# Cross attention of the third layer: keys as the stationary operand, scores in columns

### What does this kernel compute?

```python
def _L2_xattn_ref(x, context, Wq, Wk, Wv, Wo):      # x 1x128x256, context 1x12544x256
    q = (x @ Wq).reshape(B, N, HEADS, DIM_HEAD)
    k = (context @ Wk).reshape(B, M, HEADS, DIM_HEAD)
    v = (context @ Wv).reshape(B, M, HEADS, DIM_HEAD)
    sim = jnp.einsum('bihd,bjhd->bhij', q, k) * SCALE
    attn = jax.nn.softmax(sim, axis=-1)
    out = jnp.einsum('bhij,bjhd->bihd', attn, v)
    out = out.reshape(B, N, INNER)
    return out @ Wo
...
x = x + _L2_xattn_ref(_layernorm(x, axis=-1), ctx_1024, ctx_1024, L2_xattn_Wq, ...)
```

### What was edited?

The keys become the stationary operand and the query the moving one, so that scores come out with 128 keys on the partitions and 128 tokens in the columns: the layout in which the values are weighed. A head goes in 14 units of 8 and 6 blocks in turn. VectorE keeps a running maximum over all blocks in a tile of 1024 columns; at the head's end that is reduced to one maximum for each of 128 key rows and token, turned on TensorE, reduced again, and spread back over the partitions by a product with ones. ScalarE copies the scores to `com.S`, VectorE adds the negative maximum there, ScalarE takes the exponential in place, TensorE weighs the values straight from `com.S`, and GpSimd adds the exponentials of all units into a tile of sums. The weighing of head h runs among the scores of head h + 1. Key banks, key tiles, score banks, weights and queries have two buffers each, and the values come in four slots of one unit.

New lines of the core (removed ones stand in the kernel above):

```diff
+    UNITS = 14
+    SLOTS = 4
+    def blocks_of(u):
+        return 8 if u % 2 == 0 else 6
+    def first_of(u):
+        return u // 2 * 14 + u % 2 * 8
+    def half_of(u):
+        return blocks_of(u) // 2 * P
...
+        keys = [spare[0][:, 0:512], ph.sb("keys", [P, 512])]
+        out_parts = spare[1][:, 0:P]
+        select = spare[1][:, P:P + VW]
+        wk_cur = [spare[1][:, n:n + P].rearrange("p (k e) -> p k e", k=KT) for n in (2 * P, 3 * P)]
+        q_cur = [ph.sb(f"q_cur{i}", [P, P]) for i in range(2)]
+        values = [ph.sb(f"values{j}", [P, 8, VW]) for j in range(SLOTS)]
+        tops, top = ph.sb("tops", [P, 1024]), ph.sb("top", [P, P])
+        sums, sum_of_blocks = [ph.sb(f"sums{i}", [P, 1024]) for i in range(2)], ph.sb("sum_of_blocks", [P, P])
+        largest, diagonal, minus = ph.sb("largest", [P, 1]), ph.sb("diagonal", [P, P]), ph.sb("minus", [P, P])
+        ones, inverse = ph.sb("ones", [P, P]), ph.sb("inverse", [P, 1])
+        scores_ps = [ph.ps(f"scores{i}", [P, 1024]) for i in range(2)]
+        keys_ps = [ph.ps(f"key_bank{i}", [P, 512]) for i in range(2)]
+        out_bank, misc = ph.ps("out", [P, 512]), ph.ps("misc", [P, 512])
+        out_ps = out_bank[:, 0:P]
...
+        def load_values(h, odd, u, first=False):
+            j = (odd * UNITS + u) % SLOTS
+            if not first:
+                hold(sp, held, weighed, h * UNITS + u + 1 - SLOTS)
+            sp.dma_start(values[j][:, 0:blocks_of(u), :],
+                         scr.v["v2"][bass.ds(h, 1), :, first_of(u):first_of(u) + blocks_of(u), :]
                          .rearrange("a p c e -> (a p) c e")).then_inc(v_loaded[j], 16)
...
+        def add(h, odd, u):
+            n = blocks_of(u) * P
+            hold(pool, held_by_pool, exp_done, h * UNITS + u + 1)
+            if u == 0:
+                nc.gpsimd.tensor_copy(sums[odd][:, 0:n], in_memory(u)).then_inc(added, 1)
+            else:
+                pool.wait_ge(added, h * UNITS + u)
+                nc.gpsimd.tensor_tensor(sums[odd][:, 0:n], sums[odd][:, 0:n], in_memory(u),
+                                        ALU.add).then_inc(added, 1)
+        def pool_head(h, odd, more=True, first=False):
+            if more:
+                pool.wait_ge(keys_full, (h + 1) * UNITS)
+                take_weights(h + 2, odd)
+                pool.wait_ge(scores_full, (h + 1) * UNITS)
+                take_query(h + 2, odd)
+            if not first:
+                pool.wait_ge(blocks_summed, h - 1)
+            for u in range(UNITS):
+                add(h, odd, u)
...
+        def key_product(h, odd, u, first=False):
+            if u == 0:
                 pe.wait_ge(wk_cur_ready, h + 1)
...
+            if not (first and u < 2):
+                pe.wait_ge(keys_copied, h * UNITS + u - 1)
+            n = half_of(u)
             for k in range(KT):
                 for half in range(2):
...
+                    c = u % 2 * 1024 + half * n
+                    last = nc.tensor.matmul(keys_ps[u % 2][half * VW:(half + 1) * VW, 0:n], wk_cur[odd][:, k, :],
+                                            ahead.piece[u // 2][:, k, c:c + n],
                                             start=(k == 0), stop=(k == KT - 1))
             last.then_inc(keys_full, 1)
...
+        def scores(h, odd, u, first=False):
+            if u == 0:
                 pe.wait_ge(q_cur_ready, h + 1)
...
+            pe.wait_ge(keys_copied, h * UNITS + u + 1)
+            if not (first and u < 2):
+                pe.wait_ge(stored, h * UNITS + u - 1)
+            for i in range(blocks_of(u) // 2):
+                for half in range(2):
+                    rows = slice(half * VW, (half + 1) * VW)
+                    c = half * 512 + i * P
+                    last = nc.tensor.matmul(scores_ps[u % 2][:, c:c + P], keys[u % 2][rows, i * P:(i + 1) * P],
+                                            q_cur[odd][rows, :], start=True, stop=True)
+            last.then_inc(scores_full, 1)
+        def weigh(pair, odd, u):
+            h = pair * 2 + odd
+            m = odd * UNITS + u
+            pe.wait_ge(v_loaded[m % SLOTS], (pair * (2 * UNITS // SLOTS) + m // SLOTS + 1) * 16)
+            if u == 0 and not (isinstance(h, int) and h == 0):
+                pe.wait_ge(parts_ready, h)
+            pe.wait_ge(exp_done, h * UNITS + u + 1)
+            for i in range(blocks_of(u)):
+                k = first_of(u) + i
                 row = k % 2 * VW
...
+                last = nc.tensor.matmul(out_ps[row:row + VW, :], values[m % SLOTS][:, i, :],
+                                        com.S[:, k * P:(k + 1) * P], start=(k < 2), stop=(k >= CH - 2))
             last.then_inc(weighed, 1)
...
+        def turn_top(h):
+            pe.wait_ge(top_ready, h + 1)
+            pe.wait_ge(out_taken, h)
+            nc.tensor.transpose(top_ps, top[:, :], com.ident[:, :]).then_inc(top_turned, 1)
+        def spread_largest(h):
+            pe.wait_ge(diagonal_ready, h + 1)
+            nc.tensor.matmul(minus_ps, ones[:, :], diagonal[:, :], start=True, stop=True).then_inc(minus_full, 1)
+        def sum_parts(h):
             pe.wait_ge(parts_ready, h + 1)
...
+            nc.tensor.matmul(sum_ps, out_parts[:, :], select[:, :], start=True, stop=True)
+            pe.wait_ge(blocks_summed, h + 1)
+            nc.tensor.matmul(total_ps, sum_of_blocks[:, :], ones[:, 0:1], start=True, stop=True).then_inc(summed, 1)
+        def tensor_head(pair, odd, first=False, second=False, last=False):
+            h = pair * 2 + odd
+            if last:
+                turn_top(h - 1)
+            for u in range(UNITS):
+                if u == 1 and not first:
+                    spread_largest(h - 1)
+                if u < 2 and not (first or second):
+                    weigh(pair - 1, odd, u + UNITS - 2)
+                elif u >= 2 and not first:
+                    weigh(pair - 1 + odd, 1 - odd, u - 2)
+                if not last:
+                    if u + 1 < UNITS:
+                        if first and u % 2 == 1:
+                            pe.wait_ge(ctx_loaded[(u + 1) // 2], 16)
+                        key_product(h, odd, u + 1, first)
+                    elif second is not None:
+                        key_product(h + 1, 1 - odd, 0)
+                    if u == 0 and not first:
+                        turn_top(h - 1)
+                    scores(h, odd, u, first)
+                if u == 3 and not (first or second):
+                    sum_parts(h - 2)
...
+        def take_max(h, u):
+            dve.wait_ge(scores_full, h * UNITS + u + 1)
+            if u == 0:
+                nc.vector.tensor_copy(tops[:, :], scores_ps[0][:, :]).then_inc(maxed, 1)
+            else:
+                dve.wait_ge(maxed, h * UNITS + u)
+                nc.vector.tensor_tensor(by_halves(tops[:, :], u), by_halves(scores_ps[u % 2][:, :], u),
+                                        by_halves(tops[:, :], u), ALU.max).then_inc(maxed, 1)
+        def top_of_blocks(h):
+            dve.wait_ge(maxed, (h + 1) * UNITS)
+            nc.vector.reduce_max(top[:, :], tops[:, :].rearrange("p (b t) -> p t b", t=P), AX).then_inc(top_ready, 1)
+        def take_largest(h):
+            dve.wait_ge(top_turned, h + 1)
+            nc.vector.reduce_max(largest[:, :], top_ps, AX).then_inc(largest_ready, 1)
+            dve.wait_ge(largest_ready, h + 1)
+            nc.vector.tensor_scalar(diagonal[:, :], com.ident[:, :], largest[:, 0:1], -1.0,
+                                    ALU.mult, ALU.mult).then_inc(diagonal_ready, 1)
+        def shift(h, u):
+            if u == 0:
+                dve.wait_ge(minus_ready, h + 1)
+            dve.wait_ge(stored, h * UNITS + u + 1)
+            part = in_memory(u).rearrange("p (b t) -> p b t", t=P)
+            nc.vector.tensor_tensor(part, part, minus[:, :].unsqueeze(1).to_broadcast([P, blocks_of(u), P]),
+                                    ALU.add).then_inc(shifted, 1)
+        def leave_parts(h):
+            dve.wait_ge(weighed, (h + 1) * UNITS)
             nc.vector.tensor_copy(out_parts[:, :], out_ps).then_inc(parts_ready, 1)
+        def sum_of(h, odd):
+            dve.wait_ge(added, (h + 1) * UNITS)
+            nc.vector.reduce_sum(sum_of_blocks[:, :], sums[odd][:, :].rearrange("p (b t) -> p t b", t=P),
+                                 AX).then_inc(blocks_summed, 1)
+        def divide(h):
             dve.wait_ge(summed, h + 1)
+            nc.vector.reciprocal(inverse[:, :], total_ps).then_inc(inverse_ready, 1)
+            dve.wait_ge(inverse_ready, h + 1)
             nc.vector.tensor_scalar(att[:, bass.ds(h * VW, VW)], sum_ps, inverse[:, 0:1], None,
                                     ALU.mult).then_inc(out_taken, 1)
...
+        def vector_head(h, odd, first=False, second=False, last=False):
+            if not first:
+                take_largest(h - 1)
+            for u in range(UNITS):
+                if not last:
+                    take_max(h, u)
+                if not first:
```

(193 more changed lines are left out.)

91 lines of the change are left out of this document (20 added, 71 removed).

### What does the profiler show before the change?

How to read it: one execution, slowest core, us unless ns; L and a number is a source line. 1 busy time by engine, 2 the same in 40 slices (tenths; PEclk the granted TensorE clock), 3 DMA queues, 4 the chain that set the end, 5 groups by cost and what they waited for, 6 DMA issues and landing times. The chain is left out here.

```text
span 3259.2 us, 65496 instructions
## 1 busy us (share of the span) xinstructions
PE 3022.2 (93%) x23319; PEld 1909.9 (59%) x23319; DVE 1473.0 (45%) x4096; ACT 1469.7 (45%) x2522; POOL 230.1 (7%) x177
## 2 busy tenths in 40 slices
PE   8999999998797999998799999999999988999988
PEld 5555555556484666664455555555555675666678
DVE  3223232321526777765333333333333325888632
ACT  2332333333314788883244444444444432565621
POOL 2332313130000000000000000000000000000000
PEclk9999999999897999998999999999999987999979
DMA  6878787878249999965311111111111255656455
GB/s 222 285 259 255 252 253 253 253 241 277 96 144 365 363 363 373 359 258 188 136 40 59 40 59 40 59 59 40 59 55 44 78 167 152 153 148 154 117 185 188
DMA packets 301309, 577.84 MB, mean 177 GB/s; under 512 B 75569, under 2 KB 247425, under 8 KB 289921
## 3 DMA queue, kind: packets, MB, share of 16 engines
q1 hardware_dynamic: 301209, 576.58, 52.6%
HBM read 395.49 MB, written 181.05 MB: 177 GB/s over the span
## 5 line engine op out<-in xcount | busy, mean ns | idle before, releaser
L1762 DVE TENSOR_SCALAR_CACHE_REDUCE all_S<-l2x_scores 128x448 f32<-128x448 f32 x448 | 261.0, 620 | 413.9 <-PE l2x_scores L1678 413.9
L1826 ACT COPY early_nat_in<-l2x_key_bank 128x448 f32<-128x448 f32 x224 | 119.2, 532 | 485.1 <-PE l2x_key_bank L1665 483.7
L1665 PE MATMUL l2x_key_bank<-ahead_ctx,early_nat_out 128*64 128x448 f32 x1536 | 331.0, 552 | 0.0
L648 PE MATMUL prep_work<-prep_wv,prep_ctxT 128*128 128x512 f32 x688 | 300.3, 594 | 0.1
L1034 DVE CUSTOM_DVE_ANT_0 all_S<-l1x_scores,l1x_bias 128x448 f32<-128x448 f32 x448 | 261.7, 621 | 79.3 <-PE l1x_scores L946 70.4
L1270 DVE TENSOR_REDUCE l3x_rowmax<-l3x_scores 128x1 f32<-128x448 f32 x448 | 263.6, 622 | 39.5 <-PE l3x_scores L1190 38.0
L1345 ACT ACTIVATE l3x_pT<-l3x_turned 128x896 f32<-128x896 f32 x224 | 204.9, 917 | 164.4 <-PE l3x_turned L1198 161.3
L1701 PEld LDWEIGHTS l2x_out<-l2x_pT,l2x_v_half 128*64 128x64 f32 x3136 | 203.4, 137 | 96.8 <-issue 96.6
L1101 ACT ACTIVATE all_S<-all_S,l1x_negmax 128x896 f32<-128x896 f32 x224 | 232.8, 1042 | 50.4 <-DVE l1x_negmax L1047 34.5
L1841 ACT ACTIVATE all_S<-all_S,l2x_negmax 128x896 f32<-128x896 f32 x224 | 233.6, 1044 | 25.2 <-DVE l2x_total L1780 23.8
L1678 PE MATMUL l2x_scores<-early_nat_in,early_nat_out 64*128 64x448 f32 x896 | 229.1, 588 | 8.9 <-ACT early_nat_in L1826 8.2
(11 more groups left out here) (650 smaller groups left out, 4151.4 us busy)
## 6 DMA issues: line engine op xcount, KB each, us to landing
l1x_bias<-in_fside_Bx16xSxS_dram SPq DMA_DIRECT2D x112, 896.0 KB, 6.8
scratch_k<-prep_kparts SPq DMA_DIRECT2D x84, 672.0 KB, 3.3
l1x_k_half<-scratch_k SPq DMA_DIRECT2D x32, 1568.0 KB, 9.9
l2x_v_half<-scratch_v SPq DMA_DIRECT2D x32, 1568.0 KB, 6.3
keys_k<-scratch_k SPq DMA_DIRECT2D x32, 1176.0 KB, 7.3
scratch_k<-prep_kparts SPq DMA_DIRECT2D x56, 448.0 KB, 4.9
scratch_v<-prep_st_v SPq DMA_DIRECT2D x11, 2048.0 KB, 9.3
scratch_v<-prep_st_v SPq DMA_DIRECT2D x14, 1536.0 KB, 7.2
```

Source lines behind the costliest of these rows:

```text
L648: last = nc.tensor.matmul(w[:, h, :], ctxT[:, k, j * P:(j + 1) * P], wv2[:, k, h * 512:(h + 1) * 512], start=(k == 0), stop=(k == KT - 1))
L1665: last = nc.tensor.matmul(keys_ps[half * VW:(half + 1) * VW, 0:HB], wk_cur[:, k, :], ahead.piece[c // 2][:, k, cols], start=(k == 0), stop ...
L1762: nc.vector.tensor_scalar(com.S[:, b * HB:(b + 1) * HB], scores_ps[half][:, 0:HB], 1.0, -3.4e38, ALU.mult, ALU.max, accum_out=rowmax[:, b: ...
```

### How fast was the old version?

| | us |
|---|---|
| three timed runs, median | 3257.34 |
| lowest and highest | 3256.66 to 3260.52 |
| the profiled execution | 3260.9 |
| its span | 3259.2 |
| busy in the span: TensorE, VectorE, ScalarE, GpSimd | 3022.2, 1473.0, 1469.7, 230.1 |
| busy from 1900 to 2100 us, inside this stage: TensorE, VectorE, ScalarE, GpSimd | 197.49, 75.25, 94.14, 1.76 |

### Faster or slower?

The edit saved 4.9% of the run time.

The changed kernel takes 3096.32 us (median of four runs, 3094.20 to 3106.31), the kernel before 3257.0 us in the same comparison: a ratio of 0.9511 (95% interval 0.9500 to 0.9522), 160.7 us less.

What follows compares the result with a forecast made beforehand. TensorE was taken to stay the bound. 15 steady heads save 138 us, the first about 5, the last costs about 10 more: 3257 - 133 is about 3125 us, 8 times in 10 between 3065 and 3210.

Steps and rivals of the forecast that it cites:

- the transposes of the blocks: TensorE, per group of 7 blocks: the transposes take 0.98 us, of which about 0.9 goes when they are removed.
- The new loads of the scores: TensorE's scores: 64x128 loads of 184 ns run side by side in two row halves; 14 records take 1.05 to 1.3 us.
- The steady head: 15 steady heads: each falls from 62.2 us to 50 to 53.5, say 53, saving 9.2 each, 138 us.
- a short wait at the turn: Turn of the head: maximum, transpose, product and shift follow each other; the short wait is included in 53 us per head.
- The other engines: VectorE, GpSimd and ScalarE in a steady head: all stay under 53 us, so TensorE stays the bound.
- VectorE's sum: VectorE per head: two passes per group, about 1.1 us each, make 31 us, plus about 4 of small work.
- ScalarE's bound of 36 us: ScalarE per head: two long passes, 1.04 us at most, and the key copy stay below 36 us.
- The strongest rival: VectorE's shift waits a whole GpSimd add: 61 us per head, about 64 with unhidden loads, 3290 us; slower overall 0.13.
- The last head: Last head: shift, exponential and sum run with nothing beside them, costing about 10 us more.
- The first head: First head of the stage: with two key banks it saves about 5 us.

### Why was the prediction right, and which of its terms were mis-sized?

**The main cause.** The kernel became 160.7 us faster because the transposes of the blocks, and the TensorE time that they took, are gone. TensorE was the bound before and is after: it was busy for 98.7% of the steady part before and for 96.5% after. With the transposes alone put back into the changed kernel, the time went from 3096.32 to 3275.46 us, and a head from 51.0 to 63.2 us; the kernel before has 62.7. With the transposes and copies left out of the old kernel, which then weighs each group ahead of the next head's scores, it came down from 3257.6 to 3120.7 us with its old buffers. The prediction put about 0.9 us per group of 7 blocks on the transposes; the run that put them back gives 12.2 us per head, 0.87 us per unit.

The forecast of about 3125 us was 29 us too long, inside its range of 3065 to 3210. That it came so near is in part luck, as two misses had opposite signs: the 15 steady heads gained 37 us more than forecast, and the last head lost 12 us more.

**The new loads of the scores.** The step was that a weight load for every 128 keys runs side by side in the two row halves, so that scores cost 1.05 to 1.3 us per 7 blocks instead of 1.02. They cost 1.05, the cheap end: over 200 us, 432 loads of 187 ns each filled 26.9 us, beside 31.4 us of the matmuls that used them. The Trainium skill, "TensorE: Matmul & The Clock Gate", section "The mechanism", says that a weight load overlaps with matmuls in flight when it goes to another row group (here the other half of the rows). The trace agrees.

**The steady head, mis-sized by 2 us.** The term was that each of 15 heads falls from 62.2 to 53 us and saves 9.2, 138 us in all; measured were 62.7 and 51.0, 11.7 us each and 175.3 in all. The 53, a short wait at the turn included, stood near the dear end of a range from 50 to 53.5 us that was left open for the new loads, and these came out at the cheap end. The timeline of TensorE in the kernel before gives one group:

```profile
2554.59 1.72 PE L1665 MATMUL l2x_key_bank<-ahead_ctx,early_nat_out 128*64 128x448 f32 x8
2556.14 1.04 PE L1701 MATMUL l2x_out<-l2x_pT,l2x_v_half 128*64 128x128 f32 x14
2557.11 0.98 PE L1687 MATMUL l2x_turned<-all_ident,all_S 128*128 128x128 f32 x7
2558.02 1.02 PE L1678 MATMUL l2x_scores<-early_nat_in,early_nat_out 64*128 64x448 f32 x4
2558.97 1.72 PE L1665 MATMUL l2x_key_bank<-ahead_ctx,early_nat_out 128*64 128x448 f32 x8
```

The one in the kernel after gives a pair of units, 14 blocks as in two groups:

```profile
2341.79 1.46 PE L1710 MATMUL l2x_key_bank<-ahead_ctx,early_nat_out 128*64 128x384 f32 x8
2343.21 1.16 PE L1726 MATMUL l2x_scores<-l2x_q_cur,early_nat_in 64*128 64x128 f32 x16
2344.30 0.88 PE L1741 MATMUL l2x_out<-all_S,l2x_values 128*64 128x128 f32 x12
2345.01 1.89 PE L1710 MATMUL l2x_key_bank<-ahead_ctx,early_nat_out 128*64 128x512 f32 x8
2346.83 0.94 PE L1726 MATMUL l2x_scores<-l2x_q_cur,l2x_keys 64*128 64x128 f32 x12
2347.70 1.09 PE L1741 MATMUL l2x_out<-all_S,l2x_values 128*64 128x128 f32 x16
2348.62 1.46 PE L1710 MATMUL l2x_key_bank<-ahead_ctx,early_nat_out 128*64 128x384 f32 x8
```

From start to start the pair takes 6.83 us, where two groups before took 8.76 (4.38 each). Of the 1.93 us, 1.82 are the two transposes (0.91 each, from their start to that of the scores). Keys, scores and weighing together went from 6.94 to 6.83 us, with weighing cheaper (0.71 + 0.92 against 2 x 0.97) and the key products dearer (1.42 + 1.82 against 2 x 1.55); no run isolated why. Seven pairs are 47.8 us, 13.5 less than 14 groups before. The other 3.2 us of a head, 1.3 before, are the small products and waits at its turn and at the loop's.

**The other engines.** The step was that all stay below 53 us a head. They do: VectorE took 43 us of a 51 us head (613.37 of 730 us busy), GpSimd 33 and ScalarE 32. But VectorE's sum was mis-sized, as 35 us were forecast, and GpSimd's, as 26 were. ScalarE's bound of 36 us was a little under its own terms: two passes of at most 1.04 us and a key copy of 0.53 us make 36.5 us per head.

The strongest rival that the prediction named is that VectorE's shift (the pass that adds the negative maximum to the scores) and GpSimd's add (the running sum of the exponentials) shut each other out. That is what happened, but less than it was priced: it was priced at a whole add, 1.89 us, for each shift, and a pair of shifts took 3.48 us where with the adds cut to one column it took 2.17, so 0.66 us for each. These 9 us a head cost next to nothing in the steady part, because VectorE still had 8 us of each head to spare: with the adds cut to one column a head took 50.75 us instead of 50.97. The timelines of VectorE and GpSimd in the kernel after show two such meetings:

```profile
2345.55 2.55 DVE L1850 TENSOR_TENSOR all_S<-all_S,l2x_minus 128x768 f32<-128x768 f32 x1
...
2348.89 1.21 DVE L1850 TENSOR_TENSOR all_S<-all_S,l2x_minus 128x1024 f32<-128x1024 f32 x1
```

```profile
2344.91 2.37 POOL L1668 TENSOR_TENSOR l2x_sums<-l2x_sums,all_S 128x1024 f32<-128x1024 f32 x1 [0.38 <-ACT all_S L1945]
2349.16 2.63 POOL L1668 TENSOR_TENSOR l2x_sums<-l2x_sums,all_S 128x768 f32<-128x768 f32 x1 [1.88 <-ACT all_S L1945]
```

The add that began first ended at 2347.28; the shift that came into it at 2345.55 ended 0.82 us behind that, so it got little or nothing done before. Where the shift began first, at 2348.89, it took its own 1.21 us and the add came out long, 2.63 us where the shortest add of the kernel took 1.80. The Trainium skill, "SBUF — State Buffer", section "Who interferes with whom", says that a VectorE instruction with two SBUF inputs contends with a GpSimd instruction that reads SBUF, that the port they share is held exclusively, and that the order of issue decides which of the two waits. The trace agrees, and with the adds cut to one column the 768-column shift fell from 2.16 to 0.95 us.

**The last head, mis-sized.** The step was that it costs about 10 us more, since shift, exponential and sum run with nothing beside them. It cost 22.1. The windows of the last head, 2567 to 2604 us before, then 2380 to 2438 us after (us from:to and length, busy us and count of PE, PEld, DVE, ACT and POOL, granted clock, DMA share, GB/s):

```profile
2567.00:2604.00 37.00, 31.97 (x317) 25.86 (x315) 9.01 (x12) 19.89 (x34) 0.00 (x0) 1.00 0.35 112
```

```profile
2380.00:2438.00 58.00, 36.87 (x254) 29.85 (x250) 39.29 (x24) 14.96 (x17) 34.83 (x14) 0.55 0.31 95
```

VectorE and GpSimd are busy for 39 and 35 us here, and their instructions take turns, as the groups from 2386 to 2424 us show for the shift; the adds take 3.03 us for 1024 and 2.23 us for 768 columns:

```profile
L1850 DVE TENSOR_TENSOR all_S<-all_S,l2x_minus 128x768 f32<-128x768 f32 x6 | 16.1, 2680 | 0.0
...
L1850 DVE TENSOR_TENSOR all_S<-all_S,l2x_minus 128x1024 f32<-128x1024 f32 x6 | 15.4, 2558 | 0.0
```

VectorE never waits before a shift, and TensorE follows its pace. The granted clock fell to 0.50 at about 2378 us, towards the end of a wait of 3.92 us for the last maximum, and its mean over the window is 0.55; the output product takes 6.55 us instead of 3.72. With the adds cut to one column the last head took 39.7 us instead of 60.1, and the product still took 6.53. The first head gained 7.7 us, where 5 were forecast.

### What carries over to other kernels?

If TensorE is the bound, choose the operand that stays in place so that a product comes out in the layout that the next product reads; the transpose that this saves is worth its whole TensorE time, here 12 us of 63 per head. The work that moves to other engines costs little as long as each of them has room: here VectorE rose from 38% to 84% busy, and with GpSimd's adds cut to one column a steady head took only 0.2 us less. Count that room with the stretches in which two engines shut each other out: in the last head, where VectorE's shifts and GpSimd's adds ran almost without a pause, a pair of shifts took 5.24 us, and 2.17 us with the adds cut to one column. And price a pipeline's last round by itself, since there an engine that had room can set the pace, as VectorE did here.

### What did the runs show of the hardware that was not expected?

A reduction of 1024 columns to 128 that reads with a stride of 128 elements took 1.95 to 2.00 us on VectorE, where an unstrided one of 1024 columns to 16 in an earlier stage took 1.22 us; it stayed at 1.92 to 2.00 us with GpSimd's adds cut to one column, so the shut-out is not its cause. The two also differ in their number of results, so that the stride is the cause is not shown. It stands at the turn of each head, where TensorE then waits about 1 us for the maximum that it turns.

TensorE stopped for 2.39 to 2.90 us at the start of weighing, five times, 102.3 to 102.8 us apart, which is one pass of the new two-head loop: the waits of TensorE in the kernel after, 1640 to 2370 us (us in total, times, longest).

```profile
PE l2x_out L1741 <- issue: 13.0, 5, 2.9
PE l2x_misc L1749 <- DVE l2x_top L1836: 9.7, 9, 1.2
```

The one-head loop of the kernel before shows no such wait, and of the two queues that the profile marks as instruction queues one rose from 54 to 121 packets (q8) and the other fell from 46 to 38 (q14). That the longer loop reads its instructions again at each pass fits this, but it was not tested.

In the old kernel without transposes the clock fell to its lower level within a single wait of 2.40 us and stayed there for some 7 us, though TensorE had been fully busy up to that wait. In the five waits of 2.39 to 2.90 us of the changed kernel's loop it did not fall: the granted clock behind each of them was 1.00. What makes the difference was not tested.
